# Causal mask operands of the score products: bf16 to fp32r

**Trace summary.** The page is one execution under the profiler, slowest core; times in us unless marked ns, Lnnn a source line. Parts: engine busy times, 40 slices in busy tenths (PEclk is TensorE's granted clock), DMA queues, the critical chain, the costliest instruction groups (busy, mean ns, idle before and its releaser), DMA issues. The chain is left out here.

```text
span 441.0 us, 12777 instructions
## 1 busy us (share of the span) xinstructions
PE 416.6 (94%) x4942; PEld 323.8 (73%) x4942; DVE 347.1 (79%) x765; ACT 288.4 (65%) x554; POOL 319.2 (72%) x289
## 2 busy tenths in 40 slices
PE   7896999999999999999999999999986997999992
PEld 6675777777777777777777777778775785787881
DVE  1587788888888898998888898888836577777774
ACT  3495778788777787787887878788752353444340
POOL 2169786888767789987879988887783446847583
PEclk9897899999999999999999999999998999999997
DMA  7107898898887689977879898998984132232321
GB/s 181 58 0 134 155 146 148 141 133 159 154 157 146 121 147 139 183 150 154 165 142 154 134 158 150 171 178 159 181 161 149 34 96 74 77 117 74 119 73 48
DMA packets 178715, 57.52 MB, mean 130 GB/s; under 512 B 167040, under 2 KB 174208, under 8 KB 178464
## 3 DMA queue, kind: packets, MB, share of 16 engines
q1 hardware_dynamic: 178512, 56.12, 67.5%
q10 hardware_dynamic: 144, 0.59, 0.6%
HBM read 13.64 MB, written 1.11 MB: 33 GB/s over the span
## 5 line engine op out<-in xcount | busy, mean ns | idle before, releaser
L446 POOL TENSOR_TENSOR ph<-p,ph 128x896 f16<-128x896 f32 x64 | 120.2, 1899 | 47.3 <-ACT ph L618 36.3
L603 ACT ACTIVATE p<-ps_s,top 128x128 f32<-128x128 f32 (+3 forms) x256 | 117.6, 531 | 33.8 <-DVE top L792 33.5
L787 DVE TENSOR_REDUCE top_raw<-ps_s 128x2 f32<-128x256 f32 (+3 forms) x128 | 102.3, 820 | 19.9 <-PE ps_s L1027 19.6
L1022 PE MATMUL ps_s<-kt,qt 64*128 64x128 f32 (+3 forms) x768 | 91.9, 350 | 1.0 <-DVE kt L779 0.8
L1047 PE MATMUL ps_y<-v,p_t 128*128 128x66 bf16 x640 | 82.5, 196 | 2.9 <-DMA p_t<-ph 1.2
L1048 PE MATMUL ps_y<-v,p_t 128*128 128x64 bf16 x640 | 81.9, 193 | 0.0
L1050 PE MATMUL ps_y<-v,p_t 128*128 128x66 bf16 x640 | 81.8, 194 | 0.0
L1049 PE MATMUL ps_y<-v,p_t 128*128 128x64 bf16 x640 | 81.7, 193 | 0.0
L1022 PEld LDWEIGHTS ps_s<-kt,qt 64*128 64x128 f32 x768 | 57.7, 187 | 28.3 <-issue 23.3
L705 ACT ACTIVATE qt<-ps_s 128x512 fp32r<-128x512 f32 x64 | 38.2, 599 | 56.8 <-PE ps_s L301 56.5
L1047 PEld LDWEIGHTS ps_y<-v,p_t 128*128 128x128 f16 x640 | 62.6, 98 | 15.4 <-issue 10.5
(11 more groups left out here) (152 smaller groups left out, 858.4 us busy)
## 6 DMA issues: line engine op xcount, KB each, us to landing
c_row<-c_rows SPq DMA_DIRECT2D x32, 256.0 KB, 3.2
x_nat<-in_L_attn_x_dram SPq DMA_DIRECT2D x4, 256.0 KB, 4.5
p_t<-ph SPq DMA_TRANSPOSE x64, 5.6
w_raw<-in_L_ffn_W_dram SPq DMA_DIRECT2D x8, 128.0 KB, 2.7
out_dram<-x SPq DMA_DIRECT2D x3, 256.0 KB, 3.6
q_raw<-in_L_attn_Q_dram ACTq DMA_DIRECT2D x1, 512.0 KB, 5.9
k_raw<-in_L_attn_K_dram SPq DMA_DIRECT2D x1, 512.0 KB, 7.6
v_raw<-in_L_attn_V_dram SPq DMA_DIRECT2D x1, 512.0 KB, 5.4
```

The costliest lines, as they stand in the source:

```text
L446: pool.tensor_tensor(ph[:, n % 2, h, 1, cols], p[:, n % 2, h, cols], ph[:, n % 2, h, 0, cols], ALU.subtract).then_inc(lo_23, 1)
L603: nc.scalar.activation(p[:, n % 2, h, Q_AT[q]:Q_AT[q] + w], ps_s[:, (3 * n + k) % 2, h, S_AT[q]:S_AT[q] + w], ACT.Exp, bias=top[:, n % 2, ...
L787: nc.vector.tensor_reduce(top_raw[:, n % 2, q, :, 0], ps_s[:, (3 * n + k) % 2, :, S_AT[q]:S_AT[q] + w], AX.X, ALU.max, negate=True).then_i ...
L1022: nc.tensor.matmul(banks[h][:, S_AT[q]:S_AT[q] + w], qt[rows[h], n % 2, a, q * P:w], kt[rows[h], n % 2, c, 0:w], start=i == 0, stop=False)
```

**Starting point.**

- median of 3 runs: 443.73 us (443.05 to 444.08)
- profiled execution, its own time: 442.78 us
- its span, first to last instruction: 441.0 us
- TensorE (PE) busy: 416.6 us, 94%
- weight loads (PEld) busy: 323.8 us, 73%
- VectorE (DVE) busy: 347.1 us, 79%
- GpSimd (POOL) busy: 319.2 us, 72%
- ScalarE (ACT) busy: 288.4 us, 65%
- mean granted TensorE clock: 0.978

**Computes.**

```python
q = jnp.einsum('qdh,bcd->bhcq', Q, x) * sq
k = jnp.einsum('qdh,bcd->bhcq', K, x) * sq
att = jnp.einsum('bhcq,bhCq->bhcC', q, k) / d_query
causal = jnp.arange(T)[:, None] >= jnp.arange(T)[None, :]
att = jnp.where(causal, att, -jnp.inf)
p = jax.nn.softmax(att, axis=-1)
y = jnp.einsum('bhcC,bhCv->bhcv', p, v)
```

**Change tried.** The tile `half_b`, which holds both operands of the mask products (the identity's halves and the triangle's halves with zeros beside them), becomes fp32r in place of bf16. Its fills write the same values through a view as fp32. The matmul calls are the same lines; the products are now of fp32r by fp32r.

```diff
-        half_b = sb("half_b", [P, 2, 3 * DQ], BF16)
+        half_b = sb("half_b", [P, 2, 3 * DQ], F32R)
@@ gpsimd
-                pool.memset(half_b[:, :, 0:2 * DQ], 0.0).then_inc(const_step, 1)
-                pool.memset(half_b[:, 0, 2 * DQ:], 0.0).then_inc(const_step, 1)
-                pool.memset(half_b[:, 1, 2 * DQ:], MASKED).then_inc(const_step, 1)
+                pool.memset(half_b[:, :, 0:2 * DQ].bitcast(F32), 0.0).then_inc(const_step, 1)
+                pool.memset(half_b[:, 0, 2 * DQ:].bitcast(F32), 0.0).then_inc(const_step, 1)
+                pool.memset(half_b[:, 1, 2 * DQ:].bitcast(F32), MASKED).then_inc(const_step, 1)
```

**Effect.** The kernel now needs 1.5% more time.

| | before | after |
|---|---|---|
| median | 443.68 us (443.05 to 444.08, 4 runs) | 450.09 us (449.10 to 452.40, 4 runs) |
| ratio | | 1.0153 (95% interval 1.0111 to 1.0196) |
| span of the profiled execution | 441.0 us | 447.6 us |

The change makes the kernel 6.4 us slower. The busy times of the page of after show where to look: weight loads rose from 323.8 to 345.6 us, matmuls from 416.6 to 422.6; the other engines moved by 1.3 us or less. The views write f32 for fp32r too.

The account below looks back on a forecast made before the run. TensorE, busy 59.97 of 60 us, was taken to bound the kernel. The terms 0.18 + 3 x 0.07 = 0.39 us a slot, times 32, gave about 12.5 us more; 457 us was expected, from 449 to 468.

Parts of the forecast that it names:

- TensorE sets the pace and passes the loss on: From 180 to 240 us TensorE is busy 59.97 of 60 us; time added there should reach the end almost whole.
- the weight, not the stream, makes a small fp32r product slow: Score products: three fp32r pairs take 0.40 us at 128 columns, 0.44 at twice the columns, so the weight sets the pace.
- The price of an fp32r pair: Mask pairs as fp32r: 0.13 us each, read from three pairs of score products taking 0.40 us up to the mask.
- +0.18 was forecast: First block of a slot: its mask becomes two times 0.13, 0.27 us in place of 0.09, 0.18 us more.
- +0.07 each was forecast: Other three blocks of a slot: one pair slowed from about 0.06 to 0.13 us, 0.07 us more each.
- the lowest case that it worked out: All four blocks of a slot grow by only 0.07 us: 9 us more in all.
- the one to which it gave 0.05: The outcome "same" for the kernel's time, chance 0.05, beside faster 0.07 and slower 0.88.
- The way to a faster kernel: Turning from bf16 back to fp32r costs 0.13 us; two blocks a slot save it, ending near 436 us; faster 0.07.

**Why the prediction was right in direction and too high in size.**

The main cause of the 6.4 us lost, shown: an fp32r weight of 128 columns costs TensorE 0.11 us from load to load in the same rows, and the mask's products stream only about 0.055 us each (what 128 columns more add between score products), so their loads no longer hide as the bf16 ones did. A mask is two pairs of products, a pair being the same product for the two heads on the two halves of the rows, started together; there is one mask for each of the four query blocks of a slot. The slot of the attention grew from 9.17 to 9.40 us, and TensorE had no idle time to take it: from 60 to 315 us it was busy for 254.94 of 255 us before. With half the columns streamed in every fp32r mask product, which leaves part of the mask out, two pairs of mask loads stayed at 0.22 us in the first block, the slot was still 0.14 us above before, and the kernel took 446.94 us beside 444.16 before. With half the weight columns in one product of two, those loads, and the mask of the first block with them, went from 0.22 to 0.17 us; the kernel took 449.07 us.

- That TensorE sets the pace and passes the loss on was right. The masks of a slot and the scores behind them grew by 0.23 us, the slot by 0.23 too, and 28 slots by 6.3 of the 6.6 us of the span. DVE's wait for mask products rose from 19.6 to 28.5 us, as a consequence.
- That the weight, not the stream, makes a small fp32r product slow was right: it was argued from one pair of rows, and halving the stream and halving the weight both bear it out.
- The price of an fp32r pair was mis-sized. The prediction took 0.13 us, a third of the 0.40 us from the first scores to their mask. That stretch also holds the start of the piece, where nothing is loaded ahead: its second pair starts 0.16 us behind its first, its third 0.11 behind that. Pairs that follow each other take 0.11. So the first block's mask went from 0.10 to 0.22 us, +0.12 where +0.18 was forecast.
- In the other three blocks +0.07 each was forecast and +0.05 came. One load of the two lies behind the stream of the scores: with that load halved these blocks stayed at 0.26 to 0.27 us. Of the second, what is beyond its predecessor's stream shows, by estimate 0.11 - 0.055 = about 0.055 us.
- A term was missing: behind the first block's mask the next scores reach their own mask 0.04 us sooner. After a bf16 mask their load began just 0.02 to 0.03 us ahead of their first product; after an fp32r mask it is 0.06 us ahead. With the mask of the first block alone in fp32r the gain was there (0.41 us in place of 0.44), with those of the other three alone it was not (0.44).
- So a slot grew by 0.23 us, not 0.39, which is 7.4 us over 32 slots in place of 12.5. The forecast of 457 us stood a little above even its own sum (456); 450.09 us lies near the low end of its range, below the lowest case that it worked out (9 us, about 453), so that the range held is in part luck. If a change under 2% is called the same, the outcome, +1.5%, is the one to which it gave 0.05; by the interval of the ratio, 1.0111 to 1.0196, it is a loss all the same.
- The medians differ by 6.4 us, less than 7.4. The profiled execution of before lost up to about 1.7 us to the lower clock between 14 and 25 us, and that of after ran there at 1.00; from 60 to 315 us the clock was full in both. For the timed executions it is only likely that the clock explains the rest. At mean clocks of 0.982 and 0.983 after took 449.10 and 449.49 us, and before 442.5 us at 0.982 (median of 4); at 0.979 after took 450.68 and 452.40 us, and before 443.8 us at 0.978 to 0.979 (median of 9). These differences, 6.8 and 7.7 us, lie on both sides of 7.4, but they rest on few executions.
- The way to a faster kernel, that the turn from bf16 back to fp32r costs 0.13 us and would vanish (8.3 us over 32 slots, which makes 435 rather than the 436 us named), is refuted: the blocks ahead of 128-row work took 0.26 to 0.27 us as fp32r, not less than their 0.22 as bf16. The trace of before spoke against it already, as the mask of block 3 took the same 0.22 us ahead of bf16 products (below). Only the 0.04 us of the second block's scores are of that kind.

```profile
203.28 0.28 PE L1027 MATMUL ps_s<-half_b 64*128 64x128 bf16 x4
203.50 0.20 PE L1047 MATMUL ps_y<-v,p_t 128*128 128x66 bf16 x1
```

The start times of the weight loads show the mechanism in the first block. Before (the timeline of PEld, start and length in us):

```profile
196.98 0.12 PEld L1027 LDWEIGHTS ps_s<-half_b 64*128 64x128 bf16 x4
197.06 0.42 PEld L1022 LDWEIGHTS ps_s<-kt,qt 64*128 64x128 f32 x6
```

And after:

```profile
191.09 0.30 PEld L1027 LDWEIGHTS ps_s<-half_b 64*128 64x128 f32 x4
191.31 0.42 PEld L1022 LDWEIGHTS ps_s<-kt,qt 64*128 64x128 f32 x6
```

Four bf16 loads and the way to the next took 0.08 us; four fp32r loads 0.22. The mask's first product starts 0.01 us behind its bf16 load (196.99) and 0.06 us behind its fp32r load (191.15). The Trainium skill, page "TensorE: Matmul & The Clock Gate", section "LDWEIGHTS (loading the stationary operand)", has a load take its number of columns divided by 1.2, in ns. By that the estimate for 128 columns is 107 ns and for 64 columns 53; the 0.11 us from load to load agree, and so do the 0.05 us less in the kernel whose first product of two had 64 weight columns.

The same page of the Trainium skill, section "Weight-path perf modes — Fast Weight Load (FWL) and DoubleRow", says that loads of 128 columns in types other than FP32 get a faster path, measured at about twice the speed. The traces have 96 ns for the bf16 load and 185 for the fp32r one, a factor of 1.9, so fp32r behaves here as FP32 does in that sentence; between starts the gap is wider (0.08 against 0.22 us for four loads).

**What to carry to other kernels.**

For a product with few streamed columns, count the weight load: if load and stream are of like size, the type of the weight can decide the time, even where the operands hold only an identity, zeros and a constant. Read the price from starts of loads that follow each other in the same rows, not from a stretch that begins at rest, and compare the whole sequence, because a load that one product hides is waited for by the next.

**What the runs showed of the hardware beyond that.**

A small product of another type changes its neighbours as well: fp32r scores took 0.44 us to their mask behind a bf16 product and 0.40 to 0.41 behind an fp32r one, with nothing of their own changed. And with half the columns streamed in fp32r the first mask gave 0.03 us and the scores behind it took 0.03 more: between loads that set the pace, a shorter stream only moves the wait.
